# Fetching the home rows of 100 of 196 edge columns in a later layer

## The chip, the cores and the metric

One core of one Trainium2 chip. The metric is the device time of one execution in microseconds; the kernel before was run three times.

## The reference, cut to what matters

A graph of 50,000 nodes with 256 features and 25,000 edges `src -> dst`, sorted by `dst`, goes through four blocks. Each ends with a residual sum and a layer norm.

```
x = layernorm(x + hypergraph(hypergraph(x)))     # edges as node/hyperedge pairs, sums by segment
x = layernorm(x + gat(gat(x)))                   # two attention layers, 4 heads, self loops added
x = layernorm(x + relu(batchnorm(gcn(x))))
x = layernorm(x + gat(relu(layernorm(gat(x)))))
```

An attention layer computes `h = x @ W`, a logit for every edge from the rows of its source and its target, a softmax over the edges of a target, and the weighted sum of the source rows `h[src]`.

## The kernel before, in words

The 25,000 edges lie in a tile of 128 partitions by `C` = 196 columns. After the hypergraph block the nodes are kept in another order: each node has a *home* row in tables of 2 x 128 x 196 rows, and the DRAM table `HOME` gives it for every node number. All layers behind gather the source rows of the edges from such tables, so each edge needs the home of its source: `nsrc32[p, c] = HOME[src32[p, c]]`. The first attention layer reads a table with two rows per node (`XH` seen as pairs), so its index is `psrc32 = 2 * nsrc32 + 1`; the layers behind it use `nsrc32` itself.

**The second hypergraph layer** (`hyper_layer_phase`, tag `e1`) has an up part, which gathers node rows and sums them by hyperedge, and a down part (L838 to L861 on GpSimd), which goes through the columns two by two from the last to the first. For every pair TensorE turns, multiplies and sums, ScalarE copies the totals to `e_tot` (L1108), and GpSimd scatters them with two indirect DMAs that add into DRAM (L847). The adds of one pair start only when those of the pair before have landed (L845). The work is laid out in ticks, 11 ticks from the first step of a pair to its adds; the adds of pair q stand at tick q + 11. In the same ticks 0 to 97 GpSimd gathers the homes, two columns per tick, behind the adds (L857). At the end VectorE waits for all of them and computes `psrc32` (L1017), and GpSimd waits for all adds (L861).

**The first nodes phase** (`first_nodes_phase`) follows: layer norm, the product with the first attention weights, and a scatter of rows to their homes in `XH`.

**The first attention layer** (`layer_phase`, tag `l1`) joins two classes by ticks. `Edges` goes through the columns in 25 batches of `BC` = 8 (the last of 4): GpSimd gathers the rows of a batch with one indirect DMA per column (L1791) into one of three buffers, VectorE computes logits (L1956), weights the rows (L1995) and accumulates them (L2011). `Nodes` goes through 98 tiles of 4 columns of node rows: own part, sum, ELU, transpose, product, store. The ticks of a batch follow from `ORDER` (L58), which sets tiles that need edges between tiles that don't: `at(b)` (L1763) is the tick at which VectorE accumulates batch b, 11 ticks for 3 batches. The logits of batch b stand at tick `at(b) - 3`, its runs are complete at the end of tick `at(b) + 1`. GpSimd gathers batch b from tick `at(b - 3) + 2` on, two columns per tick, once the runs of batch b - 3 are complete (the wait on `s_run`, L1789), since it overwrites that batch's buffer. No engine is held to a tick: each works through its own list in order and waits on semaphores alone. The first gathers in ticks 33 to 36 are those of batch 10.

Of the kernel before, what the change touches and what calls it, by code (L numbers as in the profile page):

```python
# [5 lines left out]
F32 = mybir.dt.float32  # L6
B16 = mybir.dt.bfloat16
I32 = mybir.dt.int32
ALU = mybir.AluOpType
# [3 lines left out]
P = 128  # L13
N = 50000
# [14 lines left out]
C = -(-E // P)  # L29
LASTRUN = E - (P - 1) * C  # L30
BC = 8
WIDTH = [min(BC, C - c) for c in range(0, C, BC)]
NBAT = len(WIDTH)
RW = 264
# [10 lines left out]
GATHERS = 2  # L45
# [9 lines left out]
assert N == 2 * E and C == TR * J  # L55

LATE = 8
ORDER = [(1, 0)]  # L58
for _t in range(TR - 1):
    ORDER.append((0, _t))  # L60
# [646 lines left out]
def hyper_layer_phase(nc, S, tag, table, tw, sums, w1, w2, nodes, clear, up, scatter=None, listing=None, homes=None, gather=None, early=None):  # L707
# [10 lines left out]
    with Scope(nc, tag) as s:  # L718
# [86 lines left out]
        with s.block() as block:  # L805

            @block.gpsimd
            def _(pool):
                for tick in range(up_ticks):
                    t = tile(tick, 0)  # L810
                    if t is None or early and t < RG:
                        continue
                    if t >= RG:
                        pool.wait_ge(s_run, t - RG + 1)
                    for j in range(J):
                        col = J * t + j
                        pool.indirect_dma_start(out=g[:, t % RG * J + j, :], out_offset=None, in_=table,
                                                in_offset=bass.IndirectOffsetOnAxis(ap=S["src32"][:, col:col + 1], axis=0),
                                                bounds_check=table.shape[0] - 1, oob_is_err=False).then_inc(s_g[t % RG], 16)
                    if home and t == RG + 2:  # L820
                        home.gpsimd(pool)
                pool.wait_ge(s_r0, 1)
                for b in range(RR):
                    pool.wait_ge(s_sv[b], 16 * len(range(b, TR, RR)))
                pool.indirect_dma_start(out=rows[:, 0, :], out_offset=None, in_=sums,
                                        in_offset=bass.IndirectOffsetOnAxis(ap=S["repair32"][:], axis=0),
                                        bounds_check=PC - 1, oob_is_err=False).then_inc(s_row, 16)
                pool.wait_ge(s_rep, 1)
                pool.indirect_dma_start(out=sums, out_offset=bass.IndirectOffsetOnAxis(ap=S["repair32"][:], axis=0),
                                        in_=rows[:, 0, :], in_offset=None,  # L830
                                        bounds_check=PC - 1, oob_is_err=False).then_inc(s_fix, 16)
                pool.wait_ge(s_fix, 16)
                pool.indirect_dma_start(out=rows[:, 1, :], out_offset=None, in_=sums,
                                        in_offset=bass.IndirectOffsetOnAxis(ap=S["zpos32"][:], axis=0),
                                        bounds_check=PC, oob_is_err=False).then_inc(s_zr, 16)
                if home:
                    pool.wait_ge(home.s_st, 16)
                for tick in range(down_ticks):  # L838
                    q = pair(tick, ADD)
                    if q:  # L840
                        pool.wait_ge(s_cp, q)
                        if q == 1:
                            pool.wait_ge(clear, 16 * filled)
                        else:
                            pool.wait_ge(s_add, 32 * (q - 1))  # L845
                        for k in range(2):
                            pool.indirect_dma_start(out=nodes, out_offset=bass.IndirectOffsetOnAxis(ap=idx[q % DEEP][:, k:k + 1], axis=0),  # L847
                                                    in_=tot[q % 2][:, k, :], in_offset=None, bounds_check=nodes.shape[0] - 1,
                                                    compute_op=ALU.add).then_inc(s_add, 16)
                    for col in range(2 * tick, min(2 * tick + 2, C)):  # L850
                        if scatter:
                            out, index, data = scatter
                            pool.indirect_dma_start(out=out, out_offset=bass.IndirectOffsetOnAxis(ap=index[:, col:col + 1], axis=0),
                                                    in_=data[:, col:col + 1], in_offset=None, bounds_check=N - 1,
                                                    oob_is_err=False).then_inc(s_side, 16)
                        else:
                            pool.indirect_dma_start(out=S["nsrc32"][:, col:col + 1], out_offset=None, in_=gather,  # L857
                                                    in_offset=bass.IndirectOffsetOnAxis(ap=S["src32"][:, col:col + 1], axis=0),
                                                    bounds_check=N - 1, oob_is_err=False).then_inc(s_side, 16)
                pool.wait_ge(s_side, 16 * C)  # L860
                pool.wait_ge(s_add, 16 * C)  # L861

            @block.vector
            def _(dve):
# [148 lines left out]
                        parts.append(diagonals(q))  # L1013
                    take_turns(parts)
                if gather is not None:
                    dve.wait_ge(s_side, 16 * C)
                    dve.tensor_scalar(S["psrc32"][:], S["nsrc32"][:], 2.0, 1.0, ALU.mult, ALU.add)  # L1017

            @block.tensor
            def _(pe):  # L1020
# [669 lines left out]
class Edges:  # L1690


    def __init__(self, nc, S, s, table, tw, index, acc, heads, first, slots, load=None, bias=None):
        self.bias, self.s_ad = bias, s.sem("target_logits_biased")
        self.S, self.table, self.tw, self.index, self.heads, self.load, self.acc = S, table, tw, index, heads, load, acc
        H = heads
# [66 lines left out]
    def at(self, b):  # L1763
        return self.first + self.spot[2 * b] - self.spot[0] if b < NBAT - 1 else self.at(b - 1) + 3

    def join_at(self):
        return self.at(NBAT - 1) + 3

# [11 lines left out]
        return self.run[b % self.nrun][:, WIDTH[b] - 1, :]  # L1780

    def gpsimd(self, pool, tick):
        for b in range(NBAT):
            start = 0 if b < self.ng else self.at(b - self.ng) + 2
            for k in range(WIDTH[b]):
                if start + ((k + b * BC) // BC if b < self.ng else k // GATHERS) != tick:
                    continue
                if b >= self.ng and k == 0:
                    pool.wait_ge(self.s_run, b - self.ng + 1)  # L1789
                col = b * BC + k  # L1790
                pool.indirect_dma_start(out=self.g[b % self.ng][:, k, :], out_offset=None, in_=self.table,  # L1791
                                        in_offset=bass.IndirectOffsetOnAxis(ap=self.index[:, col:col + 1], axis=0),
                                        bounds_check=self.table.shape[0] - 1,
                                        oob_is_err=False).then_inc(self.s_g[b % self.ng], 16)
        if tick == self.join_at() - 1:
            pool.wait_ge(self.s_hp0, 1)
            for b in range(self.nrun):
                pool.wait_ge(self.s_sv[b], 16 * len(range(b, NBAT, self.nrun)))
            pool.indirect_dma_start(out=self.hp[:, :], out_offset=None, in_=self.acc,
                                    in_offset=bass.IndirectOffsetOnAxis(ap=self.S["repair32"][:], axis=0),  # L1800
                                    bounds_check=PC - 1, oob_is_err=False).then_inc(self.s_hp, 16)
# [74 lines left out]
    def vector(self, dve, tick):  # L1876
        parts = []
        if tick == 0:
            parts.append(self.target_logits(dve) if self.heads else self.clear(dve))
        for b in range(NBAT):  # L1880
            at = self.at(b)
            if self.heads and tick == self.share_at(b) + 1:
# [11 lines left out]
        if 0 <= r < 5:  # L1894
            parts.append(self.join(dve, r))
        return parts

    def clear(self, dve):
        dve.memset(self.run[self.nrun - 1][:], 0.0)
# [963 lines left out]
def gnn_kernel(nc, A, out):  # L2863
# [19 lines left out]
    with Scope(nc, "k") as s:  # L2883
        S = {"scope": s, "cleared0": s.sem("cleared0"), "cleared1": s.sem("cleared1")}
        for name, shape, dt in (
            ("same", [P, C], F32), ("slots", [P, C], F32), ("headend", [P, C], F32), ("keep_back", [P, C], F32), ("slotcut", [P, C], F32),
            ("cut", [P, HEADS * (C + NBAT) + 1], F32), ("cut1", [P, C + NBAT + 1], F32),
            ("repair32", [P, 1], I32), ("dinv", [P, 2 * C], F32), ("dinvs", [P, C], F32), ("asd", [P, C, 2 * HEADS], F32),
            ("nsrc32", [P, C], I32), ("psrc32", [P, C], I32), ("minus_one", [P, 1], F32),
            ("ids", [P, 2 * C], F32), ("ids32", [P, 2 * C], I32), ("loop", [P, 2 * C], F32), ("loopcut", [P, C], F32), ("holecut", [P, C], F32),  # L2890
            ("ident", [P, P], F32), ("ones", [P, P], F32), ("spread_in", [P, P], F32),
            ("join", [P, P], F32), ("joinT", [P, P], F32), ("joincut", [P, P], F32), ("minus_half", [P, 64], F32),
# [14 lines left out]

        with Scope(nc, "z") as z:
            for name, shape, dt in (
                ("src32", [P, C], I32), ("keep", [P, C], F32), ("skey", [P, C], F32), ("dummy32", [P, 2], I32),  # L2910
                ("dummy", [P, 2], F32), ("einv_end", [P, C], F32), ("einv_first", [P, 1], F32), ("zeinv", [P, 1], F32),
                ("zlast", [P, 2], F32), ("zpos32", [P, 1], I32), ("zero", [P, CLEAR, SW], F32),
                ("home32", [P, NB * J], I32), ("nodeid", [P, NB * J], F32), ("row_a", [P, RW], F32),
# [7 lines left out]
            with Scope(nc, "v") as v:  # L2921
# [4 lines left out]
                with Scope(nc, "w") as w:  # L2926
# [8 lines left out]

        asd = h1[0:PC, D:RW].rearrange("(p l) w -> p l w", l=C)
        layer_phase(nc, S, "l1", dict(kind="l1a", rows=h1, rw=RW, weight=S["w_L1b"], out=T["HBT"], self_act=2),
                    dict(table=pairs, tw=RW, index=S["psrc32"], acc=T["GSUMS"], load=asd))
        layer_phase(nc, S, "l2", dict(kind="l1b", rows=T["HBT"], rw=RW, resid=x1, out=T["X2"], self_act=2),
                    dict(table=T["HBT"], tw=RW, index=S["nsrc32"], acc=T["GSUMS"], bias=S["logit_b"]))  # L2940

# [36 lines left out]
```

## Time and profile before

| | us |
|---|---|
| three runs | 6680.61, 6688.76, 6698.6 |
| median | 6688.76 |
| the profiled execution | 6672.33 |
| its span, first to last instruction | 6670.6 |

The profile is one execution. Its time is the span and 1.7 us around it, and lies 16.4 us below the median of the three runs. Busy time in the profile is that of an engine's own instructions; for an indirect DMA on GpSimd (POOL) it is the time that GpSimd spends on issuing it, and the transfer itself goes on behind that.

### The profile page before, as it was taken

Reading aid. Unit: us, or ns where it says so; the run is one execution under the profiler, and the core shown is the slowest. Engines: PE = TensorE matmul, PEld = TensorE weight load, DVE = VectorE, ACT = ScalarE, POOL = GpSimd, SP = SyncE. Lnnn points to the kernel's source line nnn. Section 1 sums busy time; section 2 is a strip of 40 time slices with the busy share of each in tenths; the row PEclk is TensorE's granted clock in tenths of the full one; section 3 lists DMA queues with packets and bytes.
Section 4 is the critical chain, followed back from the end, with each engine's and each line's share of the span. In section 5 each row is a group of like instructions: output and inputs, shape, how many; then the busy total and the mean of one; then the engine's idle time right before and its main releaser. Section 6 shows DMA issues by size and latency. Waiting matters only on the chain. (4 is left out here: it accounts for less than half of the span.)

```text
span 6670.6 us, 78383 instructions
## 1 busy us (share of the span) xinstructions
PE 4330.5 (65%) x19189; PEld 3128.3 (47%) x19189; DVE 4683.8 (70%) x15403; ACT 3122.8 (47%) x6788; POOL 3882.3 (58%) x3139
## 2 busy tenths in 40 slices
PE   3568884028887677759966665997899477780000
PEld 1247773017775566557732222555777355560000
DVE  6635554645554666489869997886888799966776
ACT  0023331003333445368846665775777377782333
POOL 4757776757776466677345443650111578856776
PEclk9689997569999899879977887998999788895555
DMA  8744455864444677599869897997999587766665
GB/s 302 286 120 77 77 81 120 328 235 77 80 77 56 233 252 254 206 280 338 296 211 309 304 305 243 387 376 266 341 344 345 193 284 278 276 228 220 227 232 202
DMA packets 616419, 1558.53 MB, mean 234 GB/s; under 512 B 126988, under 2 KB 283090, under 8 KB 599038
## 3 DMA queue, kind: packets, MB, share of 16 engines
q1 hardware_dynamic: 430270, 1159.75, 49.8%
q0 software_dynamic: 185696, 393.77, 21.8%
q8 instruction: 158, 2.59, 0.2%
q14 instruction: 295, 2.42, 0.1%
HBM read 794.19 MB, written 811.66 MB: 241 GB/s over the span
## 5 line engine op out<-in xcount | busy, mean ns | idle before, releaser
L847 POOL DMA_INDIRECT NS<-e_tot,e_idx x392 | 646.1, 1648 | 281.1 <-ACT e_tot L1110 108.6
L1791 POOL DMA_INDIRECT l_eg<-HBT,k_nsrc x392 | 471.4, 1203 | 368.6 <-DVEq L2016 137.9
L981 DVE TENSOR_SCALAR e_eq<-e_pk,z_skey 128x128 f32<-128x128 f32 x588 | 203.9, 347 | 618.5 <-DMA NS<-e_tot,e_idx 584.3
L1244 POOL DMA_INDIRECT XH<-n_o,z_home x392 | 384.7, 981 | 275.4 <-DVE n_o L1306 161.0
L2397 PE MATMUL l_pm<-k_w_L3b,l_zt 128*128 128x258 f32 x1568 | 404.8, 417 | 130.5 <-ACT l_o L2456 128.8
L1268 PE MATMUL n_pm<-z_w_L1a,n_zt 128*128 128x264 f32 x1568 | 406.2, 411 | 108.7 <-DVE n_o L1306 92.2
L2371 PE MATMUL l_ps<-l_a,k_ident 128*128 128x512 f32 x392 | 287.9, 824 | 232.4 <-DVE l_a L2649 202.3
L2535 ACT ACTIVATE l_a<-l_a,l_eshare 128x64 f32<-128x64 f32 (+1 forms) x980 | 280.5, 373 | 309.4 <-DVE l_eshare L2053 175.3
L2011 DVE SCALAR_TENSOR_TENSOR l_erun<-l_erun,k_same,l_eg 128x260 f32<-128x260 f32 (+2 forms) x880 | 419.4, 477 | 4.1 <-DVE l_erun L2011 0.5
L2397 PEld LDWEIGHTS l_pm<-k_w_L3b,l_zt 128*128 128x128 f32 x1568 | 321.8, 211 | 190.1 <-issue 139.3
L2726 DVE BATCH_NORM_STATS2 l_bs<-l_a 128x6 f32<-128x256 f32 x1016 | 404.2, 414 | 1.2
L2397 PE MATMUL l_pm<-k_w_L1b,l_zt 128*128 128x264 f32 x1568 | 372.4, 391 | 31.2 <-ACT l_o L2456 31.0
L1056 PE MATMUL e_po<-z_w_e2n,e_hid 128*128 128x256 f32 x1584 | 379.4, 383 | 19.5 <-DVEq L944 19.5
L1268 PEld LDWEIGHTS n_pm<-z_w_L1a,n_zt 128*128 128x128 f32 x1568 | 305.1, 202 | 184.0 <-issue 83.1
L1498 POOL TENSOR_TENSOR n_rs<-n_ve,k_minus_half 128x8 f32<-128x8 f32 x49 | 80.2, 1638 | 521.0 <-DVE n_ve L1656 521.0
L1065 PE MATMUL e_pr<-e_zt,z_w_n2e 128*128 128x256 f32 x1584 | 376.3, 381 | 0.8 <-ACT e_hid L1130 0.7
L1791 POOL DMA_INDIRECT l_eg<-XH,k_psrc x196 | 297.8, 1520 | 128.7 <-DVEq L2016 68.8
L1834 PE MATMUL l_pb<-l_jx,k_ones 128*128 128x128 f32 x26 | 5.2, 351 | 564.7 <-DVE l_jx L2071 564.7
L1535 PE MATMUL n_pm<-k_w_L3a,n_zt 128*128 128x264 f32 x1568 | 367.7, 388 | 0.1
L2484 ACT ACTIVATE l_z<-l_a,l_nb,l_rs 128x256 f32<-128x256 f32 x624 | 322.0, 588 | 80.2 <-DVE l_nb L2790 41.6
L2388 PE MATMUL l_pm<-l_zt,k_w_L 128*128 128x512 f32 x784 | 353.3, 593 | 0.0
L2397 PEld LDWEIGHTS l_pm<-k_w_L1b,l_zt 128*128 128x128 f32 x1568 | 292.8, 192 | 87.3 <-issue 41.6
(443 smaller groups left out, 13353.1 us busy)
## 6 DMA issues: line engine op xcount, KB each, us to landing
HBT<-l_o SPq DMA_DIRECT2D x196, 528.0 KB
l_a<-HBT SPq DMA_DIRECT2D x156, 528.0 KB
GSUMS<-l_erun SPq DMA_DIRECT2D x72, 1056.0 KB
NS<-z_zero SPq DMA_DIRECT2D x100, 520.0 KB
l_a<-XH SPq DMA_DIRECT2D x98, 528.0 KB
HA<-n_o SPq DMA_DIRECT2D x98, 528.0 KB
l_a<-HA SPq DMA_DIRECT2D x98, 528.0 KB
X<-l_z SPq DMA_DIRECT2D x98, 520.0 KB
```

The costliest lines, as they stand in the source:

```text
L847: pool.indirect_dma_start(out=nodes, out_offset=bass.IndirectOffsetOnAxis(ap=idx[q % DEEP][:, k:k + 1], axis=0), in_=tot[q % 2][:, k, :], ...
L1056: mm = pe.matmul(po[:, k, :], hid[q % 2][:, i, k * P:(k + 1) * P], w2[:, i, 0:D], start=i == 0, stop=i == KC - 1)
L1065: mm = pe.matmul(pr[:, n, :], w1[:, i, n * P:(n + 1) * P], zt[q % 2][:, i].rearrange("p j n -> p (j n)"), start=i == 0, stop=i == KC - 1)
L1244: pool.indirect_dma_start(out=T["XH"], out_offset=bass.IndirectOffsetOnAxis(ap=S["home32"][:, col:col + 1], axis=0), in_=o[t % RO][:, j, : ...
L1268: last = pe.matmul(pm[h][:, i, 0:RW], zt[t % 2][:, k, h * (J // 2) + i, :], weight[:, k, :], start=k == 0, stop=k == KC - 1)
L1535: last = pe.matmul(pm[h][:, i, 0:RW], zt[t % 2][:, k, h * (J // 2) + i, :], weight[:, k, :], start=k == 0, stop=k == KC - 1)
L1791: pool.indirect_dma_start(out=self.g[b % self.ng][:, k, :], out_offset=None, in_=self.table, in_offset=bass.IndirectOffsetOnAxis(ap=self.i ...
L2011: lk.link(dve.scalar_tensor_tensor(rt[:, k, 0:n], before, S["same"][:, b * BC + k:b * BC + k + 1], g[:, k, 0:n], ALU.mult, ALU.add))
L2388: last = pe.matmul(self.pm[u % 2][:, m, :], self.weight[:, k, m * P:(m + 1) * P], zt[:, k].rearrange("p j n -> p (j n)"), start=k == 0, st ...
L2397: last = pe.matmul(self.pm[h][:, i, 0:self.wc], zt[:, k, h * (J // 2) + i, :], self.weight[:, k, 0:self.wc], start=k == 0, stop=k == KC - 1)
L2484: last = act.activation(z[:, j, 0:D], a[:, j, 0:D], ACT.Identity, bias=self.nb[b][:, col:col + 1], scale=self.rs[b][:, col:col + 1])
L2726: self.stat_lk.link(dve.bn_stats(bs[:, u % 2 * J + j, :], a[:, j, 0:D]))
```

## The change

`HERE` is 96. The down part of the second hypergraph layer gathers the homes of columns 0 to 95 alone. Those of columns 96 to 195 (batches 12 to 24) are gathered by `Edges` in the first attention layer, two per tick from tick `home_at(b) = at(b - 3) - 5` on, ahead of the row gathers of that tick. VectorE computes their part of `psrc32` in a new step `places` at tick `home_at(b) + 4`, and GpSimd waits for that step ahead of the row gathers of the batch. `src32`, the index of the home gathers, moves to a scope that lives longer.

```diff
+HERE = 12 * BC
...
-                        else:
+                        elif col < HERE:
                             pool.indirect_dma_start(out=S["nsrc32"][:, col:col + 1], out_offset=None, in_=gather,
...
-                pool.wait_ge(s_side, 16 * C)
+                pool.wait_ge(s_side, 16 * (C if scatter else HERE))
...
-                    dve.wait_ge(s_side, 16 * C)
-                    dve.tensor_scalar(S["psrc32"][:], S["nsrc32"][:], 2.0, 1.0, ALU.mult, ALU.add)
+                    dve.wait_ge(s_side, 16 * HERE)
+                    dve.tensor_scalar(S["psrc32"][:, 0:HERE], S["nsrc32"][:, 0:HERE], 2.0, 1.0, ALU.mult, ALU.add)
...
+    def home_at(self, b):
+        return self.at(b - self.ng) - 5
...
     def gpsimd(self, pool, tick):
+        for b in range(HERE // BC, NBAT if self.homes is not None else 0):
+            for k in range(WIDTH[b]):
+                if self.home_at(b) + k // GATHERS == tick:
+                    col = b * BC + k
+                    pool.indirect_dma_start(out=self.S["nsrc32"][:, col:col + 1], out_offset=None, in_=self.homes,
+                                            in_offset=bass.IndirectOffsetOnAxis(ap=self.S["src32"][:, col:col + 1], axis=0),
+                                            bounds_check=N - 1, oob_is_err=False).then_inc(self.s_home[b % 3], 16)
...
                     pool.wait_ge(self.s_run, b - self.ng + 1)
+                    if self.homes is not None and b * BC >= HERE:
+                        pool.wait_ge(self.s_place, b - HERE // BC + 1)
...
+        for b in range(HERE // BC, NBAT if self.homes is not None else 0):
+            if tick == self.home_at(b) + 4:
+                parts.append(self.places(dve, b))
...
+    def places(self, dve, b):
+        S, cols = self.S, slice(b * BC, b * BC + WIDTH[b])
+        dve.wait_ge(self.s_home[b % 3], 16 * sum(WIDTH[i] for i in range(HERE // BC, b + 1) if i % 3 == b % 3))
+        dve.tensor_scalar(S["psrc32"][:, cols], S["nsrc32"][:, cols], 2.0, 1.0, ALU.mult, ALU.add).then_inc(self.s_place, 1)
+        yield
...
-                    dict(table=pairs, tw=RW, index=S["psrc32"], acc=T["GSUMS"], load=asd))
+                    dict(table=pairs, tw=RW, index=S["psrc32"], acc=T["GSUMS"], load=asd, homes=T["HOME"]))
```

## Rows read from the trace of the kernel before

**Rows 1.** The page: span, and busy time, share and instructions of each engine.
```profile
span 6670.6 us, 78383 instructions
PE 4330.5 (65%) x19189; PEld 3128.3 (47%) x19189; DVE 4683.8 (70%) x15403; ACT 3122.8 (47%) x6788; POOL 3882.3 (58%) x3139
```

**Rows 2.** Windows: stretch, length, busy time of each engine; last clock, transfers' share, GB/s.
```profile
core 0: us, PE busy (x) PEld busy (x) DVE busy (x) ACT busy (x) POOL busy (x), PEclk, DMA share, GB/s
1460.00:1470.00 10.00, 0.70 (x2) 0.30 (x2) 0.00 (x0) 1.20 (x3) 7.56 (x9) 0.56 0.02 0
1746.40:2089.60 343.20, 294.95 (x1500) 252.21 (x1500) 174.61 (x901) 132.76 (x301) 272.92 (x200) 1.00 0.48 76
2096.00:2163.00 67.00, 36.05 (x153) 28.10 (x151) 27.26 (x141) 15.82 (x37) 33.22 (x21) 0.81 0.36 40
...
2930.00:3250.00 320.00, 297.58 (x1561) 252.44 (x1560) 316.14 (x651) 282.88 (x751) 223.05 (x142) 1.00 0.99 340
5300.00:5870.00 570.00, 447.53 (x1941) 326.13 (x1941) 527.33 (x1653) 408.05 (x874) 446.15 (x330) 0.87 0.78 277
```

**Rows 3.** Timeline of GpSimd, down part, pair 37: start, us, idle before.
```profile
1746.44 1.76 POOL L847 DMA_INDIRECT NS<-e_tot,e_idx  x1 [0.44 <-issue]
1748.51 1.58 POOL L847 DMA_INDIRECT NS<-e_tot,e_idx  x1 [0.31 <-issue]
1750.39 1.08 POOL L857 DMA_INDIRECT k_nsrc<-HOME,z_src  x1 [0.30 <-issue]
1751.78 1.05 POOL L857 DMA_INDIRECT k_nsrc<-HOME,z_src  x1 [0.30 <-issue]
```

**Rows 4.** Timeline of GpSimd, end of the down part: pairs 87, 88 and the last.
```profile
2089.62 1.71 POOL L847 DMA_INDIRECT NS<-e_tot,e_idx  x1 [0.30 <-issue]
2091.64 1.57 POOL L847 DMA_INDIRECT NS<-e_tot,e_idx  x1 [0.31 <-issue]
2096.18 1.73 POOL L847 DMA_INDIRECT NS<-e_tot,e_idx  x1 [2.97 <-DMA NS<-e_tot,e_idx]
...
2161.82 1.55 POOL L847 DMA_INDIRECT NS<-e_tot,e_idx  x1 [3.04 <-DMA NS<-e_tot,e_idx]
2163.67 1.55 POOL L847 DMA_INDIRECT NS<-e_tot,e_idx  x1 [0.30 <-issue]
```

**Rows 5.** Waits of GpSimd from 2930 to 3250: in total, times, longest.
```profile
POOL l_eg L1791 <- DVEq L2016: 58.6, 18, 4.6
POOL l_eg L1791 <- issue: 38.6, 124, 1.2
```

**Rows 6.** Timeline of GpSimd, attention layer: batches 0, 7, 12 (first, last column), 22.
```profile
2836.67 1.00 POOL L1791 DMA_INDIRECT l_eg<-XH,k_psrc  x1 [0.30 <-issue]
...
2936.84 1.82 POOL L1791 DMA_INDIRECT l_eg<-XH,k_psrc  x1 [4.04 <-DVEq L2016]
...
3026.07 1.82 POOL L1791 DMA_INDIRECT l_eg<-XH,k_psrc  x1 [0.88 <-DVEq L2016]
...
3040.49 1.21 POOL L1791 DMA_INDIRECT l_eg<-XH,k_psrc  x1 [0.30 <-issue]
...
3209.48 1.82 POOL L1791 DMA_INDIRECT l_eg<-XH,k_psrc  x1 [4.03 <-DVEq L2016]
```

**Rows 7.** Groups of GpSimd over the span: count, busy us, mean ns, idle before.
```profile
L857 POOL DMA_INDIRECT k_nsrc<-HOME,z_src x196 | 207.2, 1057 | 59.8 <-issue 59.8
```

**Rows 8.** Timeline of VectorE: L1017, and the logits' first read of batch 12.
```profile
2144.61 0.26 DVE L1017 TENSOR_SCALAR k_psrc<-k_nsrc 128x196 int32<-128x196 int32 x1
...
3054.71 0.21 DVE L1956 TENSOR_TENSOR l_ex<-l_eg,l_eade 128x32 f32<-128x32 f32 x1
```

**Rows 9.** The instructions of L825, a single gather by GpSimd: issue to landing.
```profile
DMA to landing us min/median/max: 2.5/2.8/3.1
```

**Rows 10.** Groups of VectorE from 2930 to 3250.
```profile
L2611 DVE TENSOR_TENSOR l_part<-l_erun,l_eshare 128x1024 f32<-128x1024 f32 x36 | 43.8, 1218 | 0.0
```

More of the change, by code:

```diff
@@ L1690, with __init__ @@
 class Edges:
-    def __init__(self, nc, S, s, table, tw, index, acc, heads, first, slots, load=None, bias=None):
+    def __init__(self, nc, S, s, table, tw, index, acc, heads, first, slots, load=None, bias=None, homes=None):
+        self.homes = homes
+        if homes is not None:
+            self.s_home, self.s_place = [s.pool_sem(S, f"source_homes_gathered{b}") for b in range(3)], s.sem("source_places_ready")
         self.bias, self.s_ad = bias, s.sem("target_logits_biased")
@@ L2888, in gnn_kernel @@
             ("repair32", [P, 1], I32), ("dinv", [P, 2 * C], F32), ("dinvs", [P, C], F32), ("asd", [P, C, 2 * HEADS], F32),
-            ("nsrc32", [P, C], I32), ("psrc32", [P, C], I32), ("minus_one", [P, 1], F32),
+            ("src32", [P, C], I32), ("nsrc32", [P, C], I32), ("psrc32", [P, C], I32), ("minus_one", [P, 1], F32),
             ("ids", [P, 2 * C], F32), ("ids32", [P, 2 * C], I32), ("loop", [P, 2 * C], F32), ("loopcut", [P, C], F32), ("holecut", [P, C], F32),
@@ L2909, in gnn_kernel @@
             for name, shape, dt in (
-                ("src32", [P, C], I32), ("keep", [P, C], F32), ("skey", [P, C], F32), ("dummy32", [P, 2], I32),
+                ("keep", [P, C], F32), ("skey", [P, C], F32), ("dummy32", [P, 2], I32),
                 ("dummy", [P, 2], F32), ("einv_end", [P, C], F32), ("einv_first", [P, 1], F32), ("zeinv", [P, 1], F32),
```

## The prediction

> **What bounds the kernel now.** I read the page first, then the stages of the change in the windows, then the groups of GpSimd, then its timeline in both stages and its waits. The page has GpSimd at 58% of the span [rows 1], which says nothing by itself: the two stages have different limits, and both must be read alone.
>
> The *down part* of the second hypergraph layer: GpSimd runs 272.92 us of 343.2 on 200 instructions [rows 2], and each has about 0.30 us of issue ahead of it [rows 3]: 333 us, 97%, its queue is full. But it isn't what sets the pace. Per pair of columns the queue holds two scatter-adds and two home gathers [rows 3]. The next pair's adds wait until this pair's adds have landed (the wait on `s_add`, L845). Between pair 37 at 1746.44 and pair 87 at 2089.62 (50 pairs) a pair takes 343.18 / 50 = 6.86 us [rows 3, 4]. The last pairs have no gathers beside them at all, and the adds stand idle until the landing: 3.04 us behind the last add, 10 pairs from 2096.18 to 2161.82, 6.56 us each [rows 4]. So two gathers, 2 x (1.07 + 0.30) = 2.74 us [rows 3], lie almost wholly inside a landing time that stays.
>
> The *first attention layer*: in 320 us of its steady part VectorE is busy 316.14, TensorE 297.58 at the full clock, and the transfers' share is 0.99 [rows 2]. VectorE is the bound. GpSimd looks free (223.05 of 320), but with the issue between instructions it isn't: its whole wait for VectorE is 58.6 us in 18 batches, 3.3 us each [rows 5]. A batch of 8 columns takes (3209.48 - 2936.84) / 15 = 18.18 us [rows 6], so GpSimd has 14.9 us of work in it.
>
> **The change part by part.**
>
> *Taken from the down part.* 100 gathers leave the ticks 48 to 97, that is 50 pairs. If nothing but the landing were left, a pair would fall from 6.86 to 6.56 us: 50 x 0.30 = 15 us. If the longer landings come from other work beside (the tail of the stage has transfers at 0.36 against 0.48 [rows 2]), nothing is gained. The rows give no reason for a loss. I take the middle, 8 us, bounds 0 to 15; all of it is on the path, since the stage ends with its last add.
>
> *Put into the attention layer.* Every home gather is an instruction of GpSimd's queue. Batches 12 to 24 have 12 x 8 + 4 = 100 of them. `home_at` puts batch 12's at ticks 33 to 36, where the rows of batch 10 are gathered; so during 12.5 batches GpSimd issues 16 indirect DMAs per batch instead of 8. SP's queue gets nothing.
> What does one cost here? The trace doesn't show it in this stage. A gather of pair rows took 1.00 us while VectorE was idle (2836.67), 1.21 to 1.82 us in the steady part [rows 6], and 223.05 / 142 = 1.57 us in the mean of it [rows 2, 5]. In the down part, with VectorE busy half the time, a home gather took 1.06 us [rows 7]. The nearest row is that of the same instruction beside the same VectorE work, so 1.57 us holds while VectorE runs and 1.00 us while it waits, each with 0.30 us of issue.
> GpSimd then needs at least 16 x 1.30 = 20.8 us per batch, more than 18.18: it becomes the bound, and VectorE waits for it. VectorE's work per batch stays 316.14 / 320 x 18.18 = 17.96 us; for a batch of length T it runs in 17.96 / T of it, and T = 20.8 + 16 x 0.57 x 17.96 / T, so T = 26.9 us. That is 8.7 us more, for 12.5 batches 109 us.
> Against it stands the lead that GpSimd has once: batch 12's last gather ends at 3041.70 [rows 6], VectorE first reads the batch at 3054.71 [rows 8], and a small gather lands in at most 3.1 us [rows 9], so 10 us are eaten before anybody waits. Afterwards nothing is won back: in the last batches VectorE is the bound again. Sum: +99 us. Bounds: 16 x 1.30 throughout gives 12.5 x 2.6 - 10 = +23; 16 x 1.87 throughout gives 12.5 x 11.7 - 10 = +136.
>
> *Waits that are added.* GpSimd's wait on `s_place` costs nothing: `places` of batch b stands in VectorE's order at tick at(b-3) - 1, the runs for which GpSimd waits anyway end at at(b-3) + 1. VectorE's wait on `s_home` is where part of the 8.7 us will be seen. It comes a tick or two ahead of the logits that wait for the batch gathered alongside. Queued behind it are all of VectorE's work of that tick, and through it ScalarE's exponents and TensorE's products. It is the same lateness, not a second one. The 13 `places` are small (the whole of `psrc32` took 0.26 us [rows 8]) and fall where VectorE now waits.
>
> *Without price.* The shorter L1017 ends nothing: the last adds start 19 us behind it [rows 4, 8]. `src32` only moves to a longer-lived scope. The 12,800 packets of 4 bytes: where only home gathers ran, from 1460 to 1470, the transfers' share was 0.02 [rows 2]; were they costly, the stage's 0.99 would cover nothing, but with batches of 27 us the same bytes need a third less of it.
>
> **Sum.** -8 + 99 = +91 us on the profiled execution of 6672.33 us (span 6670.6 [rows 1]), that is 6763. It lies 16.4 us below the median of the runs shown, 6688.76; on the median I predict 6780 us. About 0.3%, 20 us, is what a measurement of this kernel can tell from no change.
>
> **A rule weighed.** The gathers take 1.57 us beside a full VectorE and 1.00 beside an idle one [rows 2, 5, 6]; VectorE's bulk in the steady part is operations with two tiles as inputs (36 of 1.22 us at L2611 alone [rows 10]). The Trainium skill ("SBUF — State Buffer", "Who interferes with whom") says of such operations that they take only the read side of the port pair shared with GpSimd, "and descriptor generation needs the write interface: inferred", which would leave a gather at 1.00 us. The trace speaks against it; by that rule the sum would be the first rival's.
>
> **The rivals.**
> 1. *The gathers shrink to 1.00 us*, because what stretches them falls away once the stage is no longer full. Then T is 20.8, the layer loses 23 us, the down part gives 8: +15, 6704, within 0.3%. For it: gathers with VectorE idle do take 1.00 [rows 6]. Against: VectorE still has 17.96 of 20.8 us. By the rule above this is what happens. Chance 0.08.
> 2. *The down part is GpSimd's own*, and its 97% full queue is the bound [rows 2]: then 50 x 2.74 = 137 us go, against +99: 38 us faster, 6651. Place: the gap between a pair's second add and the next pair's first. It decides if that gap, once empty, falls by 2 us or more (99 / 50), from 3.04 to 1.05. Against it: in the pairs without gathers the gap is 2.97 at the first and 3.04 at the last [rows 4]. Chance 0.03.
> 3. *TensorE's clock falls in the new waits.* TensorE's work of a batch is 297.58 / 320 x 18.18 = 16.9 us at the full clock; at the lower level, 1.2 GHz, 33.8 us, more than T. The 12.5 batches would lose 15.6 us each: 195 - 10 - 8 = +177, 6866. For it: in the first layer of the last attention block (`l5`), where GpSimd gathers and scatters and its queue is full (446.15 us on 330 instructions in 570), the granted clock is 0.87 [rows 2]. Against: 0.87 makes 16.9 into 19.4, still under 26.9. Chance 0.05.
> That the change doesn't do what it says has little room: the 100 columns, their homes and both waits are all in the diff, and every column is fetched once.
>
> **How the numbers follow.** The forecast has 0.84, the rivals 0.08, 0.03 and 0.05. The forecast's bounds are +23 - 15 = +8 and +136, so 6697 to 6825; its lower end needs the full gain above and the shortest gathers below. The range 6722 to 6820 leaves out that end, a sliver above, and the rivals, under 0.2 in all. Faster by over 0.3%: rival 2, 0.03. Within 0.3%: rival 1 and the forecast's lowest end, 0.10. Slower: 0.87.
>
> **What would show it.** In the profile after: the down part's gap behind an add still near 3.0 us with nothing in it, and its pairs at 6.6 to 6.8 us. In the attention layer: GpSimd without waits for VectorE from batch 10 on, batches of about 27 us to batch 22, VectorE waiting for gathers (at the logits and at `places`) for about 9 us per batch, home gathers of 1.0 to 1.8 us beside the pair gathers. If GpSimd still waits for VectorE there, my step on its queue is wrong; if batches are about 21 us, the price of a gather; if TensorE's clock stays low through the stretch, the third rival holds; if pairs of the down part fall below 6 us, the second.

## The result and the profile after

| | before | after |
|---|---|---|
| runs | 8 | 8 |
| median, us | 6693.68 | 6772.04 |
| lowest and highest, us | 6680.61, 6704.89 | 6763.19, 6784.71 |
| the profiled execution, us | 6672.33 | 6785.93 |

The ratio is 1.0119, 95% interval 1.0104 to 1.0133: the changed kernel is 70 to 89 us slower. The two profiled executions lie 113.6 us apart, more than the medians. So I compare them stage by stage, from the first instruction of a stage on GpSimd to the first of the next, which shows what belongs to the change:

| stretch | before, us | after, us | difference |
|---|---|---|---|
| start to the first add of the down part | 1496.5 | 1509.8 | +13.3 |
| first add to the first add of the last pair | 665.3 | 663.6 | -1.7 |
| to the first row gather of the attention layer | 669.6 | 673.3 | +3.7 |
| the attention layer, to the next layer's first gather | 560.4 | 644.5 | **+84.1** |
| the rest | 3278.9 | 3293.1 | +14.2 |

The first, third and last stretch hold nothing that the change touches; they differ by 31 us between these two executions. The two stages of the change make -1.7 + 84.1 = +82.4 us, inside the interval of the medians. Line numbers have moved: the adds stand at L848, the homes of the down part at L858, the row gathers of the attention layer at L1807 (was L1791), its new home gathers at L1794, `places` at L1920, the first read of the rows by the logits at L1979.

**The page** of after, span and busy time of the engines:

```profile
span 6784.2 us, 78410 instructions
PE 4373.0 (64%) x19189; PEld 3154.8 (47%) x19189; DVE 4692.8 (69%) x15416; ACT 3123.8 (46%) x6788; POOL 3862.3 (57%) x3139
```

Against [rows 1] GpSimd has the same 3139 instructions and 20 us *less* work. Read by itself, the page would call this change harmless. What changed is where that work stands.

**Windows** of after, columns as in [rows 2]: pairs 37 to 86 of the down part, then 12 batches of the attention layer.

```profile
1757.67:2097.51 339.84, 294.91 (x1500) 252.20 (x1500) 177.37 (x901) 132.45 (x301) 164.27 (x100) 1.00 0.47 77
3006.67:3310.16 303.49, 233.26 (x1097) 193.24 (x1096) 219.63 (x454) 200.21 (x521) 244.98 (x192) 0.88 0.77 253
```

In the down part GpSimd's busy time falls from 272.92 to 164.27 us and the stretch from 343.2 to 339.84: 109 us of work taken out, 3.4 us gained. In the attention layer VectorE goes from 316.14 of 320 us to 219.63 of 303.49 and the transfers' share from 0.99 to 0.77; GpSimd's instructions, 0.30 us of issue included, take (244.98 + 192 x 0.30) / 303.49 = 100%. The bound has moved from VectorE to GpSimd.

**Timeline of GpSimd** in the down part after, from pair 37 on, then at pair 87:

```profile
1757.67 1.75 POOL L848 DMA_INDIRECT NS<-e_tot,e_idx  x1 [0.45 <-issue]
1759.73 1.57 POOL L848 DMA_INDIRECT NS<-e_tot,e_idx  x1 [0.31 <-issue]
1764.48 1.74 POOL L848 DMA_INDIRECT NS<-e_tot,e_idx  x1 [3.17 <-DMA NS<-e_tot,e_idx]
...
2097.51 1.73 POOL L848 DMA_INDIRECT NS<-e_tot,e_idx  x1 [3.07 <-DMA NS<-e_tot,e_idx]
```

Where two home gathers stood between the adds [rows 3], there is nothing, and the gap is still there: 3.17 and 3.07 us here, 3.21 in the mean of pairs 37 to 87 (2.94 the shortest), against 3.23 before. The idle time, in 50 pairs once filled by the gathers and labelled "issue", is now labelled in 47 places with the landing of the adds and in 2 with ScalarE's totals (`e_tot`).

Behind pair 87, where neither kernel has gathers, the ten pairs take 6.92 us in the mean, against 6.56 before [rows 4]. Three of them are held up by something else than the landing:

```profile
2124.50 1.55 POOL L848 DMA_INDIRECT NS<-e_tot,e_idx  x1 [3.41 <-ACT e_tot L1109]
...
2141.98 1.55 POOL L848 DMA_INDIRECT NS<-e_tot,e_idx  x1 [2.64 <-issue]
...
2166.92 1.55 POOL L848 DMA_INDIRECT NS<-e_tot,e_idx  x1 [3.76 <-ACT e_tot L1109]
```

The pairs that end at the first and the last of these rows take 7.01 and 7.17 us, the one with the late second add at 2141.98 takes 9.05; the other seven take 6.57 in the mean.

**Waits of GpSimd** from 3006 to 3310, and its **groups** in the same stretch:

```profile
POOL k_nsrc L1794 <- issue: 28.6, 94, 0.3
POOL l_eg L1807 <- issue: 28.4, 93, 0.3
POOL l_eg L1807 <- DVEq L2041: 2.0, 3, 1.3
POOL k_nsrc L1794 <- DVEq L2041: 0.6, 2, 0.3
```

```profile
L1794 POOL DMA_INDIRECT k_nsrc<-HOME,k_src x96 | 123.0, 1281 | 29.3 <-issue 28.6 <-DVEq L2041 0.6
L1807 POOL DMA_INDIRECT l_eg<-XH,k_psrc x96 | 122.0, 1271 | 30.3 <-issue 28.4 <-DVEq L2041 2.0
```

GpSimd's wait for VectorE, 58.6 us in [rows 5], is 2.6 us. A home gather of 4 bytes per edge costs the queue 1.28 us, a gather of whole rows 1.27: what is moved makes no difference to the queue.

**Timeline of GpSimd**, first row gathers of batches 0, 10 and 22, and of the next layer:

```profile
2846.70 1.04 POOL L1807 DMA_INDIRECT l_eg<-XH,k_psrc  x1 [6.07 <-POOLq L151]
...
3006.67 1.81 POOL L1807 DMA_INDIRECT l_eg<-XH,k_psrc  x1 [1.35 <-DVEq L2041]
...
3310.16 1.00 POOL L1807 DMA_INDIRECT l_eg<-XH,k_psrc  x1 [0.30 <-issue]
...
3491.15 0.99 POOL L1807 DMA_INDIRECT l_eg<-HBT,k_nsrc  x1 [92.58 <-POOLq L151]
```

Batches 10 to 22 take (3310.16 - 3006.67) / 12 = 25.29 us each, against 18.18. To batch 10 it is 160.0 us (159.9 before), from batch 22 on 181.0 (182.3 before). The loss lies in the batches with 16 gathers and nowhere else.

**All instructions of `places`** in after, with what ended VectorE's idle time ahead of them:

```profile
L1920 DVE TENSOR_SCALAR k_psrc<-k_nsrc x13: 171/172/404, 3032.8 to 3328.0; 128x8 int32<-128x8 int32 x12, 128x4 int32<-128x4 int32 x1
its engine sat idle before it (us, times) until:
  DMA k_nsrc<-HOME,k_src: 84.2, 12
```

The first and the last of the 13 in VectorE's timeline:

```profile
3032.85 0.17 DVE L1920 TENSOR_SCALAR k_psrc<-k_nsrc 128x8 int32<-128x8 int32 x1 [7.81 <-DMA k_nsrc<-HOME,k_src]
...
3328.02 0.17 DVE L1920 TENSOR_SCALAR k_psrc<-k_nsrc 128x4 int32<-128x4 int32 x1
```

VectorE waits 84.2 us at 12 of the 13 `places`, 7.0 us each. That is the layer's +84.1 us. The first wait already has its full size; the last `places`, that of batch 24 with 4 columns, waits for no gather.

### The profile page after: what moved, and what is told of

It is laid out like the page before. It is cut to its first block and busy times, and to the rows that moved or that the text cites. A ratio compares the mean times of both kernels' runs of the same rounds, so it can differ in the third digit from the quotient of the medians.

```text
span 6784.2 us, 78410 instructions
## 1 busy us (share of the span) xinstructions
PE 4373.0 (64%) x19189; PEld 3154.8 (47%) x19189; DVE 4692.8 (69%) x15416; ACT 3123.8 (46%) x6788; POOL 3862.3 (57%) x3139
## 5 line engine op out<-in xcount | busy, mean ns | idle before, releaser
L848 POOL DMA_INDIRECT NS<-e_tot,e_idx x392 | 643.9, 1643 | 427.3 <-DMA NS<-e_tot,e_idx 187.2
L1807 POOL DMA_INDIRECT l_eg<-HBT,k_nsrc x392 | 470.2, 1199 | 368.1 <-DVEq L2041 137.8
L2422 PE MATMUL l_pm<-k_w_L1b,l_zt 128*128 128x264 f32 x1568 | 398.0, 410 | 86.7 <-ACT l_o L2481 80.1
L2036 DVE SCALAR_TENSOR_TENSOR l_erun<-l_erun,k_same,l_eg 128x260 f32<-128x260 f32 (+2 forms) x880 | 419.7, 477 | 3.9 <-DVE l_erun L2036 0.7
L2422 PEld LDWEIGHTS l_pm<-k_w_L3b,l_zt 128*128 128x128 f32 x1568 | 322.4, 211 | 187.4 <-issue 136.3
L2422 PEld LDWEIGHTS l_pm<-k_w_L1b,l_zt 128*128 128x128 f32 x1568 | 310.3, 203 | 150.7 <-issue 96.9
L1057 PEld LDWEIGHTS e_po<-z_w_e2n,e_hid 128*128 128x128 f32 x1584 | 304.3, 193 | 65.3 <-issue 22.4
```

Of the source, the lines that this page charges most:

```text
L1057: mm = pe.matmul(po[:, k, :], hid[q % 2][:, i, k * P:(k + 1) * P], w2[:, i, 0:D], start=i == 0, stop=i == KC - 1)
L2036: lk.link(dve.scalar_tensor_tensor(rt[:, k, 0:n], before, S["same"][:, b * BC + k:b * BC + k + 1], g[:, k, 0:n], ALU.mult, ALU.add))
L2422: last = pe.matmul(self.pm[h][:, i, 0:self.wc], zt[:, k, h * (J // 2) + i, :], self.weight[:, k, 0:self.wc], start=k == 0, stop=k == KC - 1)
```

## The experiments

Five theories were to be told apart. Q: the loss is the length of GpSimd's queue. W: it is the handshake, the two waits that the change adds. T: it is the transfers of the homes. L: in the down part the landing of the adds sets the pace. P: the price of a gather is set by VectorE's operations with two inputs, which a gather that starts beside them has to sit out. All ratios are to the kernel before on the same chip. The diffs show the main lines of each edit against the changed kernel, that of third_gather against the kernel before.

**queue_only**: the homes stay in the down part, as before; 100 gathers of the same homes are issued in the attention layer into a spare tile, and nobody waits for them until the end.

```diff
-                    pool.indirect_dma_start(out=self.S["nsrc32"][:, col:col + 1], out_offset=None, in_=self.homes,
+                    pool.indirect_dma_start(out=self.spare[:, col - HERE:col - HERE + 1], out_offset=None, in_=self.homes,
...
-                    if self.homes is not None and b * BC >= HERE:
-                        pool.wait_ge(self.s_place, b - HERE // BC + 1)
...
-            if tick == self.home_at(b) + 4:
-                parts.append(self.places(dve, b))
```

> All 196 homes are fetched in the down part, as before; in the attention layer the 100 home gathers of the change are issued a second time at the same places, into a spare tile, and neither VectorE nor a row gather waits for them. The results are the reference's. Theory Q (GpSimd's queue is the bound of the layer: 16 gathers per batch don't fit into 18.2 us): the layer grows by 65 to 85 us as in the changed kernel, the kernel is slower by that against before, and VectorE's waits move from the places to the logits. Theory W (the added wait of VectorE for the landing of the home gathers is what costs, 76 us in 11 waits): within 10 us of before. Theory T (12,800 packets of 4 bytes disturb a stage whose transfers are full): +80 us as well, so this run can't tell it from Q.

Ratio 1.0147, interval 1.0125 to 1.0168. The attention layer takes 647.2 us, +87. The waits of VectorE from 3000 to 3320:

```profile
DVE l_ex L1979 <- DMA l_eg<-XH,k_psrc: 56.7, 8, 9.5
DVE l_ex L1979 <- issue: 15.6, 3, 7.4
```

With no `places` and no `s_place`, the same loss comes back at the logits. Only the place of the wait belongs to the handshake. Q stands, W falls.

**plain_ops**: the spare gathers of queue_only become 100 small operations of GpSimd that move nothing through a DMA.

```diff
+                    pool.tensor_tensor(self.spare[:, 8 * (col - HERE):8 * (col - HERE) + 8], self.S["ones"][:, 0:8], self.S["minus_half"][:, 0:8], ALU.pow).then_inc(self.s_home[b % 3], 1)
```

> As the run before, but in place of each of the 100 spare gathers GpSimd runs a small power on 128x8 elements into a spare tile; such an instruction took 1.6 to 1.9 us in the kernel before, a home gather with its issue 1.6. The results are the reference's. Theory Q: the layer grows by 65 to 100 us, since only GpSimd's time counts. Theory T and theory W: within 10 us of before, since nothing is transferred and nobody waits.

Ratio 1.0133, interval 1.0117 to 1.0148; the layer takes 656.4 us, +96. Groups of GpSimd from 3000 to 3320:

```profile
L1795 POOL TENSOR_TENSOR l_spare<-k_ones,k_minus_half 128x8 f32<-128x8 f32 x87 | 157.5, 1818 | 1.0
L1804 POOL DMA_INDIRECT l_eg<-XH,k_psrc x102 | 135.0, 1324 | 31.0 <-issue 25.6 <-DVEq L2039 5.4
```

VectorE's wait in the same stretch:

```profile
DVE l_ex L1977 <- DMA l_eg<-XH,k_psrc: 73.2, 10, 10.2
```

Without a single extra packet the loss is as large. One such operation holds the queue for 1.82 us with next to no issue time, a home gather for 1.28 + 0.30 = 1.58, and the layer's loss is the larger one in this profile; the ratios of the two runs can't be told apart. T falls; the queue's time is what counts, whatever fills it.

**spread44**: 44 columns instead of 100, spread from the layer's start on, so that about two home gathers fall into each batch; each moved batch gets a semaphore of its own.

```diff
-HERE = 12 * BC
+HERE = 19 * BC
...
-                if self.home_at(b) + k // GATHERS == tick:
-                    col = b * BC + k
+                col = b * BC + k
+                if (col - HERE) * 7 // 4 == tick:
```

> Only 44 columns (152 to 195, batches 19 to 24) are fetched in the attention layer, spread from tick 0 on at 4 gathers in 7 ticks, about 2 per batch instead of 8; the wait of VectorE at the places and that of GpSimd are as in the change. Theory Q: 2.1 x 1.87 = 3.9 us per batch against 3.3 us of room, so 0 to 12 us over the layer, and the kernel between 5 us faster and 10 slower than before. Theory W (each place costs one wait of about 7 us): 6 waits, +40 us. Theory T (in proportion to the packets): 0.44 x 84 = +37 us.

Ratio 1.0000, interval 0.9991 to 1.0010; the layer takes 561.2 us, +0.8. Groups of GpSimd, 2930 to 3250:

```profile
L1807 POOL DMA_INDIRECT l_eg<-XH,k_psrc x143 | 212.6, 1487 | 52.3 <-issue 40.9 <-DVEq L2041 11.4
L1794 POOL DMA_INDIRECT k_nsrc<-HOME,k_src x34 | 48.2, 1417 | 10.4 <-issue 10.1 <-DVEq L2041 0.3
```

GpSimd's wait for VectorE falls from 58.6 us [rows 5] to 11.7: 34 homes at 1.42 + 0.30 us are 58 us, and 47 of them came out of that wait, the rest out of shorter row gathers (1.49 us in place of 1.57). `places` and both waits are all there, and cost nothing while the queue has room. The homes are also fetched longer ahead here; that the loss doesn't need a wait for them is shown by queue_only. Q stands. The price was at the cheap end of what I had expected.

**half**: one number, so that 52 columns (6.5 batches) are moved and 48 fewer.

```diff
-HERE = 12 * BC
+HERE = 18 * BC
```

> 52 columns (144 to 195, batches 18 to 24) are fetched in the attention layer, 8 per batch as in the change. Theory Q: 6.5 batches of 25.3 us in place of 18.2, less the lead of 5 to 10 us that GpSimd has once: the layer grows by 36 to 41 us; if the cost were in proportion to the columns without a lead, 0.52 x 84 = 44. Against the 44 columns of the spread run, which cost 1 us, nearly the same number of gathers then costs 40 us, only because they come 8 per batch.

Ratio 1.0066, interval 1.0050 to 1.0083, +44 us; the layer +42.05, half of 84.1. Its first row gathers of batches 16 and 22:

```profile
3117.67 1.81 POOL L1807 DMA_INDIRECT l_eg<-XH,k_psrc  x1 [1.35 <-DVEq L2041]
...
3269.21 1.00 POOL L1807 DMA_INDIRECT l_eg<-XH,k_psrc  x1 [0.30 <-issue]
```

151.54 / 6 = 25.26 us per batch, the price of after (25.29). Six batches x 7.08 = 42.5, about the layer's 42.05; in after, 12 x 7.11 = 85.3 against 84.1. So every whole batch loses its full price and the half batch at the end nothing. The lead that my expectation took off at the start (36 to 41 us) isn't seen: the first `places` of half, at 3143.82, already waits 7.79 us. The medians, with the spread of the runs, can't tell 42 from 44.

**not_fetched**: the homes are fetched in the down part for 96 columns alone, and nothing is put into the attention layer.

```diff
+                    dve.tensor_copy(S["nsrc32"][:, HERE:C], S["src32"][:, HERE:C])
+                    dve.drain()
...
-                    dict(table=pairs, tw=RW, index=S["psrc32"], acc=T["GSUMS"], load=asd, homes=T["HOME"]))
+                    dict(table=pairs, tw=RW, index=S["psrc32"], acc=T["GSUMS"], load=asd))
```

> The down part fetches 96 columns of homes and the attention layer none: the homes of the other 100 columns are left out (the node numbers stand in their place), so all later layers gather other rows for these edges, as many as before. It measures the part taken from the down part alone. Theory L (the landing of the adds sets the pace): 0 to 15 us faster than before, 3 us by the changed kernel's trace, 8 by the prediction; the gap behind the adds stays at 3.0 to 3.2 us with nothing in it. The rival (the down part is GpSimd's own): 137 us faster.

Ratio 0.9994, interval 0.9982 to 1.0006. Pairs 37 to 87 take 6.79 us, the attention layer 560.2. GpSimd's timeline:

```profile
1758.79 1.57 POOL L848 DMA_INDIRECT NS<-e_tot,e_idx  x1 [0.31 <-issue]
1763.66 1.74 POOL L848 DMA_INDIRECT NS<-e_tot,e_idx  x1 [3.30 <-DMA NS<-e_tot,e_idx]
```

100 gathers left out altogether are worth nothing that can be measured. L stands.

**third_gather**: the kernel before, with a third gather in each of ticks 48 to 97 of the down part.

```diff
+                    if gather is not None and 48 <= tick < 98:
+                        pool.indirect_dma_start(out=S["spare32"][:, tick:tick + 1], out_offset=None, in_=gather,
...
```

> The kernel before, with one more home gather per tick in the ticks 48 to 97 of the down part, into a spare tile; the results are the reference's. Theory L (gathers in the gap are free as long as they are shorter than the landing of 3.0 us): three gathers and their issue need 3 x 1.37 + 0.31 = 4.4 us against a gap of 3.23 in the mean, so a pair grows by 1.2 us and the stage by 50 to 65 us. If a gather cost nothing there at all: 0.

Ratio 1.0092, interval 1.0075 to 1.0108, +61 us; 50 pairs go from 6.86 to 8.04 us, +59. One pair on GpSimd:

```profile
1754.63 1.76 POOL L848 DMA_INDIRECT NS<-e_tot,e_idx  x1 [0.37 <-issue]
1756.70 1.58 POOL L848 DMA_INDIRECT NS<-e_tot,e_idx  x1 [0.31 <-issue]
1758.59 1.08 POOL L858 DMA_INDIRECT k_nsrc<-HOME,z_src  x1 [0.30 <-issue]
1759.97 1.05 POOL L858 DMA_INDIRECT k_nsrc<-HOME,z_src  x1 [0.30 <-issue]
1761.33 1.16 POOL L862 DMA_INDIRECT k_spare<-HOME,z_src  x1 [0.31 <-issue]
```

Five instructions with their issue make 8 us, and no wait is left: here the queue is the bound. Two gathers, 2.74 us, fit under a landing of 3.0 to 3.3; the third, 1.47 us, costs 1.18 in each pair. An instruction of the same kind is free up to the second and costs nearly all of itself from the third on.

**split_ops**: the changed kernel, with VectorE's operations of 1024 elements with two inputs cut into two of 512, in batches 10 to 22.

```diff
-            elu = dve.scalar_tensor_tensor(a[:, :, 0:D], self.ee[u % 2][:], 1.0, v, ALU.min, ALU.max)
+            if self.kind == "l1a" and 33 <= u < 80:
+                dve.scalar_tensor_tensor(a[:, 0:2, 0:D], self.ee[u % 2][:, 0:2], 1.0, v[:, 0:2], ALU.min, ALU.max)
+                elu = dve.scalar_tensor_tensor(a[:, 2:4, 0:D], self.ee[u % 2][:, 2:4], 1.0, v[:, 2:4], ALU.min, ALU.max)
```

(and so for three more such operations)

> The changed kernel, in which VectorE's four operations of 1024 elements with two tiles as inputs (1.22 us) are each split into two of 512 (0.68 us) for the batches 10 to 22. Theory P (a gather waits for the operation that VectorE is in when it starts, and ends 0.87 us behind it, but takes 1.00 us at least): the mean gather falls from 1.27 to about 1.15 us, a batch by 1.9 us, the layer by 10 to 24 us against the changed kernel, though VectorE has 1.4 us more to do per batch. If the length of a gather goes with VectorE's busy share alone, or with the full transfers: a batch stays at 25.3 us or gets longer, 0 to +15 us.

Ratio 1.0144, interval 1.0127 to 1.0161; the layer 644.3 us, a batch 25.08. The 10 to 24 us that P promised did not come. Groups of GpSimd, 3011 to 3312:

```profile
L1794 POOL DMA_INDIRECT k_nsrc<-HOME,k_src x96 | 125.9, 1311 | 29.2 <-issue 28.9 <-DVEq L2045 0.3
L1807 POOL DMA_INDIRECT l_eg<-XH,k_psrc x96 | 116.5, 1214 | 29.3 <-issue 28.4 <-DVEq L2045 0.9
```

The mean of both stays at 1.26 us (1.28 in after). Counted over the timelines, 97 of 192 gathers take 1.05 us or more in either kernel, 1.55 us in the mean in after and 1.52 here. P's average over all gathers is wrong; what of it holds is told at the end.

No kernel of these beats both. spread44 is the only one that moves homes at no cost, and it gains nothing, as what it takes from the down part was hidden there.

## Why the prediction was right, and where it was off

**The down part** was given -8 us, bounds 0 to 15. Measured: -1.7 over the stage, 3.4 us over the 50 pairs, and nothing measurable in not_fetched. The step that names the landing of the adds as the pace was right in kind, shown from both sides by not_fetched and third_gather. Its size was off: I took half of the way to the 6.56 us of the last ten pairs [rows 4]. The median pair falls from 6.78 to 6.73 us in the 50 pairs without their gathers, and stands at 6.61 and 6.62 in the last ten of either kernel. So 6.56 is nearly what a pair takes there when it waits for the landing alone, but the 50 pairs ahead stay above it. The prediction had named that case, longer landings from other work beside, as the one in which nothing is gained; what makes them longer no run separates.

**GpSimd becomes the bound of the attention layer**: right. Its wait for VectorE is gone, its queue is full, and queue_only and plain_ops give the same loss without the handshake and without the transfers.

**The length of a batch** was put at 26.9 us, measured 25.29: the mis-sized term. 12.5 x (26.9 - 25.29) = 20 us of the forecast. Two things went into it. First, the step weighted the gathers by VectorE's share of *time*; but gathers beside an idle VectorE take 1.30 us with their issue and the others 1.87, so more of them fall into the idle time. Rightly counted, 17.96 us hold 17.96 / 1.87 = 9.6 gathers, the other 6.4 take 8.3 us, and T is 26.3. Second, 1.57 us was too dear for a gather beside a working VectorE: in after, VectorE works 219.63 / 12 = 18.30 us per batch and stands for 6.99, in which 5.4 gathers fit; the other 10.6 take 18.30 us, 1.73 each, 1.43 without issue. Counted in the trace, 131 of the 192 gathers run beside an operation of VectorE, 10.9 per batch, and take 1.41 us in the mean; the other 61 take 1.00. So the nearest row, that of the mean in the steady part [rows 2, 5], was not the price in a batch with pauses.

**The lead** was put at 10 us, had once at the start, on top of 12.5 batches. In the sum's own form 12.5 x 7.11 - 84.1 = 4.8 us stand in its place (4.0 in half), but not where I put them. At the start there is no lead: `places` of batch 12, at 3032.85, already waits 7.81 us. What comes for nothing lies at the end: the four home gathers of batch 24 end at 3317.07, 11 us ahead of its `places`. So twelve batches lose 85.3 us, and 1.3 come back from batch 22 on. The prediction took the lead at the logits, where batch 12 is first read at 3054.71 [rows 8]; but it also said that the wait comes at `places`, ahead of the logits. In queue_only, where the wait is at the logits, a batch takes 25.9 us and 12.5 x (25.9 - 18.18) - 87 = 9.5 us, the half batch at the end included: near my figure, in the other place.

So the layer's +99 became 99 - 20 + 5 = +84, and the sum +91 became +82; on the medians +78. That it came so near is in part luck: the dear gathers put 20 us too much into the sum, the lead and the down part together some 11 too little.

**The added waits** cost nothing of their own, as the step had it: 84.2 us at `places` in the place of the logits, not on top. spread44 has the handshake without the loss. That VectorE would wait at both, 9 us per batch, was off: 7.0, at `places` alone.

**The rivals.** Rival 1 wanted gathers of 1.00 us and batches of 20.8: measured 1.28 and 25.29. Its bare price is seen only while VectorE stands. Rival 2 needed the emptied gap to fall to 1.05 us: it stays at 3.21. Rival 3, the clock: TensorE was granted 0.88 in the mean of 3006.67 to 3310.16, where before it was 1.00, so part of the stretch ran at the lower of the two levels. TensorE's 233.26 us in 12 batches are 19.4 us per batch, still under 25.29, and VectorE's waits in that stretch are all at `places` (76.0 us, 11 times): TensorE waits, and is not waited for.

**The rule weighed.** The trace after decides as the trace of before had: gathers beside a working VectorE take 1.41 us in the mean, and 1.00 without.

## What to carry to other kernels

Count an engine's free time per round of the loop that binds, with the issue time of its instructions in it: a queue of 70% busy time had 3.3 us in 18.18, room for two more gathers and not for eight. Work that stands in front of a wait for something else is free where it is, and moving it gains nothing; ask what the engine would do with the time first, as leaving the work out or adding a third piece of it shows at once. And take the lead of a producer at the wait that comes first, not at the one where the data were read before.

## What the hardware showed unexpectedly

A gather's time on GpSimd hangs on the single VectorE operation beside which it starts. From after, GpSimd first, then VectorE, in the same microseconds:

```profile
3108.35 1.43 POOL L1807 DMA_INDIRECT l_eg<-XH,k_psrc  x1 [0.30 <-issue]
...
3112.86 1.97 POOL L1794 DMA_INDIRECT k_nsrc<-HOME,k_src  x1 [0.30 <-issue]
...
3122.45 1.10 POOL L1807 DMA_INDIRECT l_eg<-XH,k_psrc  x1 [0.30 <-issue]
3123.85 1.00 POOL L1807 DMA_INDIRECT l_eg<-XH,k_psrc  x1 [0.30 <-issue]
```

```profile
3107.69 1.22 DVE L2020 TENSOR_TENSOR l_eg<-l_eg 128x1024 f32<-128x1024 f32 x1
...
3112.74 1.22 DVE L2657 TENSOR_TENSOR l_a<-l_a,l_part 128x1024 f32<-128x1024 f32 x1
...
3121.46 1.22 DVE L2674 SCALAR_TENSOR_TENSOR l_a<-l_ee,l_a 128x1024 f32<-128x1024 f32 x1
3122.59 1.22 DVE L2657 TENSOR_TENSOR l_a<-l_a,l_part 128x1024 f32<-128x1024 f32 x1
3131.83 0.17 DVE L1920 TENSOR_SCALAR k_psrc<-k_nsrc 128x8 int32<-128x8 int32 x1 [8.02 <-DMA k_nsrc<-HOME,k_src]
```

The operation from 3107.69 ends at 3108.91, the gather beside it at 3109.78, 0.87 us later; that from 3112.74 ends at 3113.96, its gather at 3114.83, again 0.87; that from 3121.46 ends at 3122.68, its gather at 3123.55, 0.87. The gather at 3123.85 starts when VectorE has been idle since 3123.81 and takes 1.00. Over batches 10 to 21, 161 of 192 gathers end within 0.06 us of this: 1.00 us, or 0.87 us behind the end of the VectorE operation that runs 0.1 us into the gather, whichever is later (121 of 141 in the kernel before from 2930 to 3250, 150 of 192 in split_ops). The 0.1 and the 0.87 are read from these rows, not from a theory. In after, 61 of the 161 run beside no operation at all; of the 97 gathers that take 1.05 us or more, 92 end as said. Of the 31 that end otherwise 16 start beside an accumulation (L2036, also with two tiles as inputs) and take 1.00 us; 12 more beside the same operation fit. For the long operations that bears out the Trainium skill ("SBUF — State Buffer", "Who interferes with whom"), that a VectorE instruction with two inputs in SBUF contends with a GpSimd instruction that reads SBUF; the gathers read their index there. The same section infers that descriptor generation, since it needs the write interface, is not held up by such operations; the gathers measured here are, 1.97 us at 3112.86 against 1.00 at 3123.85.

Why shorter operations don't make the mean shorter stays open. A stretched gather ends 0.87 us behind an operation's end and the next starts 0.30 later, 1.17 in all, where one long operation takes 1.13 us net (each starts 0.09 before the one ahead has ended): gathers don't start at random beside the operations, and an average over random starts, on which P's figure rested, needn't hold. That is argued, not shown.
